# Experts of a two-layer block: routing weights spread over rows by DMA instead of by matmul, and a deeper pipeline of chunks

**Profile.** One profiled execution on the slowest core, in us unless ns is written; L12 is line 12 of the kernel. 1 busy time (PEld: TensorE's weight loads), 2 busy tenths in 40 slices (PEclk: granted clock), 3 DMA queues, 4 the chain that ended last, 5 costly groups with the idle time before them and its releaser, 6 DMA issues.

```text
span 222.2 us, 5247 instructions
## 1 busy us (share of the span) xinstructions
PE 210.8 (95%) x1692; PEld 144.3 (65%) x1692; DVE 168.1 (76%) x389; ACT 152.6 (69%) x684; POOL 109.8 (49%) x168
## 2 busy tenths in 40 slices
PE   7999999999988899999999999999988899999995
PEld 6569962765876455566655565655545478679994
DVE  3385866568558989999999999999985367565664
ACT  2256176538587999999999999999990156343330
POOL 4789138001311687777787777787761430300000
PEclk9999999999999999999999999999999999999999
DMA  5945028907800254496989323330000000000000
GB/s 142 332 110 117 0 73 249 236 17 225 249 3 15 49 137 127 131 215 141 204 170 255 82 76 99 94 96 3 3 3 0 0 3 3 0 0 3 0 0 25
DMA packets 36345, 20.48 MB, mean 92 GB/s; under 512 B 4793, under 2 KB 35166, under 8 KB 36190
## 3 DMA queue, kind: packets, MB, share of 16 engines
q1 hardware_dynamic: 36174, 20.08, 34.6%
q10 hardware_dynamic: 144, 0.07, 0.1%
HBM read 15.55 MB, written 4.33 MB: 89 GB/s over the span
## 4 chain that ended last, share of the span: by engine, by line
PE 42%; POOL 30%; ACT 11%; issue 10%; DVE 3%; DMA 2%; POOLq 1%; SPq 0%; DVEq 0%; ACTq 0%
POOL half L517 16%; POOL quart L524 8%; POOL vs L510 5%; ACT arena L687 4%; PE PS L1432 4%; PE PS L1433 3%; PE PS L1109 3%; PE PS L1074 3%; PE PS L1038 3%; PE PS L1447 3%; PE PS L1208 3%; ACT arena L678 2%; DMA cx<-in_ctx_dram 2%; PE PS L1157 2%; PE PS L1370 2%
## 5 line engine op out<-in xcount | busy, mean ns | idle before, releaser
L914 DVE TENSOR_REDUCE mD<-PS 128x4 fp32r<-128x512 f32 x128 | 82.9, 672 | 4.8 <-PE PS L1289 3.5
L687 ACT ACTIVATE arena<-PS 128x128 f32<-128x128 f32 x256 | 79.1, 474 | 0.0
L687 ACT ACTIVATION_READ_ACCUMULATOR arena<-PS 128x1 f32 x256 | 74.8, 407 | 0.0
L1289 PE MATMUL PS<-qst,kst 128*128 128x512 f32 x128 | 55.2, 434 | 2.4 <-DVE qst L898 1.2
L517 POOL TENSOR_TENSOR half<-arena 128x512 f32<-128x512 f32 x31 | 39.8, 1283 | 27.1 <-ACT arena L678 27.1
L678 ACT ACTIVATE arena<-PS 128x512 f32<-128x512 f32 x64 | 49.9, 779 | 0.0
L1296 PE MATMUL PS<-mD,minus_r 128*128 128x512 f32 x128 | 43.6, 380 | 0.0
L1289 PEld LDWEIGHTS PS<-qst,kst 128*128 128x128 f32 x128 | 23.8, 187 | 25.3 <-ACT arena L687 8.9
L1308 PE MATMUL PS<-arena,vs 128*32 128x256 f32 x512 | 34.3, 385 | 0.8 <-POOL vs L510 0.8
L1296 PEld LDWEIGHTS PS<-mD,minus_r 128*128 128x128 f32 x128 | 24.0, 188 | 3.4 <-DVE mD L914 0.8
L424 POOL TENSOR_TENSOR rstd<-mv,mhalf 128x1 f32<-128x1 f32 x12 | 6.7, 562 | 35.5 <-DVE mv L753 35.5
(11 more groups left out here) (221 smaller groups left out, 350.3 us busy)
## 6 DMA issues: line engine op xcount, KB each, us to landing
kst<-kscr SPq DMA_DIRECT2D x64, 128.0 KB, 2.8
kscr<-khi SPq DMA_DIRECT2D x8, 256.0 KB, 3.1
kscr<-arena SPq DMA_DIRECT2D x8, 256.0 KB, 3.3
cx<-in_ctx_dram SPq DMA_DIRECT2D x4, 256.0 KB, 4.9
cx<-in_ctx_dram SPq DMA_DIRECT2D x1, 1024.0 KB, 7.8
wxq<-in_L_xattn_Wq_dram SPq DMA_DIRECT2D x4, 64.0 KB, 3.5
qst<-qsel SPq DMA_DIRECT2D x16, 16.0 KB
w<-in_L_attn_qkv_w_dram SPq DMA_DIRECT2D x1, 192.0 KB, 3.0
```

The lines of the kernel that those rows point to most:

```text
L687: last = nc.scalar.activation(ex[:, t % TSLOTS, k % G, h, :], PS[:, k % SBANKS, T * h:T * h + T], ACT.Exp, scale=SCALE, accum_out=z[:, t % ...
L914: v.tensor_reduce(mD[:, k % MSLOTS, :], PS[:, k % SBANKS, :].rearrange("p (h t) -> p h t", h=GH), AX.X, ALU.max).then_inc(d_max_ready, 1)
L1289: mm(PS[:, k % SBANKS, :], kst[:, t // 2 % KPAIRS, G * (t % 2) + g, :], qst[:, t // NT, g, :, :].rearrange("p h t -> p (h t)"), start=True ...
```

**Old kernel.**

| what | value |
|---|---|
| median of 3 runs | 223.82 us (223.39 to 224.0) |
| profiled execution, its own time | 223.95 us |
| its span in the trace | 222.2 us |
| TensorE busy, whole span | 210.8 us (95%) |
| VectorE, ScalarE, GpSimd busy | 168.1, 152.6, 109.8 us |
| granted TensorE clock | 1.00 |
| first gate matmul of the experts starts | 193.05 us |
| routing weights (`wTr`) copied by ScalarE | 196.31 to 196.68 us |
| TensorE idle before the spread matmul, waiting for that copy | 0.46 us |
| gate of chunk 3 starts | 197.51 us |
| VectorE starts the last addition to x, after TensorE's last matmul | 219.62 us |
| GpSimd idle behind the last of its constants, waiting for VectorE | 4.39 us |
| load of 128 KB (`kst`), issue to landing, median | 2.8 us |
| load of 32 KB (`wgs`), issue to landing | 1.8 us |

**Reference program.**

```python
logits = x @ Wr + br;  aff = sigmoid(logits)          # x: 256 tokens x 128
top_v, top_i = top_k(aff, 8)
w_full[t, top_i] = top_v / (sum(top_v) + 1e-9)        # 256 x 32, else 0
shared = (silu(x @ Wg_s + bg_s) * (x @ Wu_s + bu_s)) @ Wd_s + bd_s
gate = silu(einsum('th,ehi->eti', x, Wg) + bg)        # 32 experts, i = 64
up   = einsum('th,ehi->eti', x, Wu) + bu
down = einsum('eti,eih->eth', gate * up, Wd) + bd
routed = einsum('te,eth->th', w_full, down)
out = x + shared + routed
```

**Modification.** The routing weights are transposed (32 x 256), copied to SBUF, stored to DRAM as they are, and loaded back in three groups of chunks (1 and 2; 3 to 8; 9 to 16) so that each expert's row of 256 weights lies on 64 partitions: 2 MB in all, in SBUF. `weighed` takes its weights from there and writes in place; the spread matmuls and their 0/1 matrix are gone, and so is the split of the weights into two parts. The freed PSUM banks let six chunks be in flight instead of three, and the hidden rows of all chunks are kept. TensorE does gate and up eight chunks ahead of down; VectorE does `gated` of chunks 0 to 8, then `weighed` of chunk 1, then per `gated` two `weighed`.

```diff
--- before.py
+++ after.py
@@ -43,6 +43,10 @@
 KPAIRS = 3
 MSLOTS = 8
 CHUNKS = B * NT // 4
+FBANKS = 6
+FAHEAD = 8
+GATES = 3
+W_LOADS = [(0, 2), (2, 8), (8, 16)]
 K_BANK = [5, 6, 4, 5, 6, 4, 5, 6]
 V_BANK = [4, 5, 6, 4, 5, 4, 6, 7]
 K_DVE = 2
@@ -62,6 +66,7 @@
             return ctx.enter_context(nc.semaphore(name))
 
         PS = ctx.enter_context(nc.psum_tensor("PS", [128, 8, 512], F32))
+        wscr = nc.dram_tensor("wscr", [E, B * T], F32, kind="Internal").ap()
         kscr = nc.dram_tensor("kscr", [2, B * NT, D, 128], F32, kind="Internal").ap()
 
 
@@ -76,7 +81,6 @@
         pick = sb("pick", [128, 128], F32R)
         minus_r = sb("minus_r", [128, 128], F32R)
         oddq = sb("oddq", [128, 1])
-        spread_r = sb("spread_r", [128, CH, 2, I], F32R)
 
 
         x = sb("x", [T, B, D])
@@ -98,7 +102,7 @@
         wus = sb("wus", [D, I])
         wds = sb("wds", [I, D])
         wd = sb("wd", [128, CH, D])
-        bd = sb("bd", [128, D])
+        bd = sb("bd", [E, D])
         rowb = sb("rowb", [128, 8, D])
         RB_V0, RB_O0, RB_F, RB_XV, RB_XO, RB_V1, RB_O1, RB_DS = range(8)
         brb = sb("brb", [128, E])
@@ -165,11 +169,10 @@
         wsum = sb("wsum", [T, B])
         wrt = sb("wrt", [T, B, E])
         wfull = sb("wfull", [T, B, E])
-        wp = sb("wp", [T, B, 2, E], F32R)
-        wTr = sb("wTr", [128, B, T], F32R)
-        sg = arena[:, 0:2 * B * T].rearrange("p (n t) -> p n t", n=2)
-        h1 = arena[:, 2 * B * T:4 * B * T].rearrange("p (n t) -> p n t", n=2)
-        hh = arena[:, 4 * B * T:7 * B * T].rearrange("p (n t) -> p n t", n=3)
+        weT = sb("weT", [E, B, T])
+        sg = arena[:, 0:GATES * B * T].rearrange("p (n t) -> p n t", n=GATES)
+        hidden = arena[:, GATES * B * T:(GATES + CH + 1) * B * T].rearrange("p (n t) -> p n t", n=CH + 1)
+        w_rows = big[:, :].rearrange("p (c t) -> p c t", c=CH)
 
 
         k_parts = [(khi[:, n, :], klo[:, n, :]) for n in range(4)]
@@ -298,9 +301,9 @@
         f_gate_up_ready = sem("f_gate_up_ready")
         f_silu_ready = sem("f_silu_ready")
         f_gated_ready = sem("f_gated_ready")
-        f_spread_ready = sem("f_spread_ready")
+        f_weights_stored = sem("f_weights_stored")
+        f_rows_loaded = [sem(f"f_rows_loaded{n}") for n in range(len(W_LOADS))]
         f_weighed_ready = sem("f_weighed_ready")
-        f_down_ready = sem("f_down_ready")
         f_sum_ready = sem("f_sum_ready")
         out_stored = sem("out_stored")
 
@@ -379,8 +382,7 @@
                     load_keys(n)
                 if n == 1:
                     sp.wait_ge(v_rows_ready, CHUNKS)
-                    sp.dma_start(bd[0:E, :], a["L1_ffn_bd"]).then_inc(ld["moe2"], 16)
-                    sp.dma_start(bd[E:2 * E, :], a["L1_ffn_bd"]).then_inc(ld["moe2"], 16)
+                    sp.dma_start(bd[:, :], a["L1_ffn_bd"]).then_inc(ld["moe2"], 16)
                     sp.dma_start(wr[:, :], a["L1_ffn_Wr"]).then_inc(ld["moe2"], 16)
                     sp.dma_start(wgs[:, :], a["L1_ffn_Wg_s"]).then_inc(ld["moe2"], 16)
                     sp.dma_start(wus[:, :], a["L1_ffn_Wu_s"]).then_inc(ld["moe2"], 16)
@@ -398,6 +400,14 @@
                     sp.dma_start(wu[:, :, :], a["L1_ffn_Wu"].rearrange("e h i -> h e i")).then_inc(ld["moe"], 16)
                 if n == 10:
                     sp.dma_start(wd[:, :, :], a["L1_ffn_Wd"].rearrange("(c u) i h -> (u i) c h", u=2)).then_inc(ld["moe"], 16)
+            sp.wait_ge(f_weightsT_ready, 1)
+            sp.dma_start(wscr, weT[:, :, :].rearrange("e b t -> e (b t)")).then_inc(f_weights_stored, 16)
+            sp.wait_ge(f_weights_stored, 16)
+            for n, (first, end) in enumerate(W_LOADS):
+                for u in range(2):
+                    sp.dma_start(w_rows[I * u:I * u + I, first:end, :],
+                                 wscr.rearrange("(c u) t -> u c t", u=2)[u, first:end, :].partition_broadcast(I)
+                                 ).then_inc(f_rows_loaded[n], 16)
             sp.wait_ge(x_ready, 5 * B + 1)
             sp.dma_start(out[0], x[:, 0, :]).then_inc(out_stored, 16)
             sp.wait_ge(out_stored, 16 * B)
@@ -462,13 +472,6 @@
             link(nc.gpsimd.memset(oddq[:, :], 0.0))
             link(nc.gpsimd.memset(oddq[32:64, :], 1.0))
             link(nc.gpsimd.memset(oddq[96:128, :], 1.0))
-            link(nc.gpsimd.memset(spread_r[:, :, :, :].bitcast(F32), 0.0))
-            for base in (0, -E):
-                link(nc.gpsimd.affine_select(out=spread_r[:, :, :, :], in_=spread_r[:, :, :, :].bitcast(F32), compare_op=ALU.not_equal,
-                                             fill=1.0, base=base, pattern=[[-2, CH], [-1, 2], [0, I]],
-                                             channel_multiplier=1))
-            link(nc.gpsimd.memset(wTr[2 * E:128, :, :].bitcast(F32), 0.0))
-            link(nc.gpsimd.memset(bd[2 * E:128, :], 0.0))
             nc.gpsimd.memset(onesm[:, :, :], 1.0).then_inc(consts_pool_ready, 1)
             gp.wait_ge(consts_pool_ready, 3)
 
@@ -720,17 +723,18 @@
 
             def silu(n):
                 act.wait_ge(f_gate_up_ready, n + 1)
-                if n >= 2:
-                    act.wait_ge(f_gated_ready, n - 1)
+                if n >= GATES:
+                    act.wait_ge(f_gated_ready, n - GATES + 1)
                 rows = 128 if n else I
                 gate_bias = V_BG + n - 1 if n else V_GS
-                nc.scalar.activation(sg[0:rows, n % 2, :], PS[0:rows, 2 * (n % 3), 0:B * T], ACT.Silu,
+                nc.scalar.activation(sg[0:rows, n % GATES, :], PS[0:rows, n % FBANKS, 0:B * T], ACT.Silu,
                                      bias=vcol[0:rows, gate_bias:gate_bias + 1]).then_inc(f_silu_ready, 1)
 
             silu(0)
+            silu(1)
             act.wait_ge(f_weightsT_psum_ready, 1)
-            nc.scalar.copy(wTr[0:2 * E, :, :], PS[0:2 * E, 7, 0:B * T].rearrange("p (b t) -> p b t", b=B)).then_inc(f_weightsT_ready, 1)
-            for n in range(1, CH + 1):
+            nc.scalar.copy(weT[:, :, :], PS[0:E, 7, 0:B * T].rearrange("p (b t) -> p b t", b=B)).then_inc(f_weightsT_ready, 1)
+            for n in range(2, CH + 1):
                 silu(n)
             act.wait_ge(x_ready, 5 * B + 2)
             act.dma_start(out[1], x[:, 1, :]).then_inc(out_stored, 16)
@@ -996,29 +1000,30 @@
             v.reciprocal(wsum[:, :], wsum[:, :])
             link(v.scalar_tensor_tensor(wrt[:, :, :], rest[:, :, :], 0.0, aff[:, :, :], ALU.is_lt, ALU.mult))
 
-            v.tensor_tensor(wfull[:, :, :], wrt[:, :, :], wsum[:, :, None].broadcast_to([T, B, E]), ALU.mult)
-            link(v.tensor_tensor(wp[:, :, 0, :], wrt[:, :, :], wsum[:, :, None].broadcast_to([T, B, E]), ALU.mult))
-            v.tensor_tensor(wp[:, :, 1, :], wfull[:, :, :], wp[:, :, 0, :].bitcast(F32), ALU.subtract).then_inc(f_weights_ready, 1)
+            v.tensor_tensor(wfull[:, :, :], wrt[:, :, :], wsum[:, :, None].broadcast_to([T, B, E]), ALU.mult).then_inc(f_weights_ready, 1)
+
             def gated(n):
                 rows = 128 if n else I
                 up_bias = V_BU + n - 1 if n else V_US
                 dve.wait_ge(f_silu_ready, n + 1)
-                dst = h1[:, n % 2, :] if n else hh[0:I, 0, :]
-                v.scalar_tensor_tensor(dst, PS[0:rows, 2 * (n % 3), B * T:2 * B * T], vcol[0:rows, up_bias:up_bias + 1],
-                                       sg[0:rows, n % 2, :], ALU.add, ALU.mult).then_inc(f_gated_ready, 1)
+                v.scalar_tensor_tensor(hidden[0:rows, n, :], PS[0:rows, n % FBANKS, B * T:2 * B * T], vcol[0:rows, up_bias:up_bias + 1],
+                                       sg[0:rows, n % GATES, :], ALU.add, ALU.mult).then_inc(f_gated_ready, 1)
 
             def weighed(n):
                 dve.wait_ge(f_gated_ready, n + 1)
-                dve.wait_ge(f_spread_ready, n)
-                if n >= 3:
-                    dve.wait_ge(f_down_ready, n - 2)
-                v.tensor_tensor(hh[:, n % 3, :], PS[:, 2 * (n % 3) + 1, 0:B * T], h1[:, n % 2, :],
-                                ALU.mult).then_inc(f_weighed_ready, 1)
-
-            gated(0)
-            for n in range(1, CH + 1):
+                for load, (first, end) in enumerate(W_LOADS):
+                    if n - 1 == first:
+                        dve.wait_ge(f_rows_loaded[load], 32)
+                v.tensor_tensor(hidden[:, n, :], hidden[:, n, :], w_rows[:, n - 1, :], ALU.mult).then_inc(f_weighed_ready, 1)
+
+            for n in range(FAHEAD + 1):
                 gated(n)
-                weighed(n)
+            weighed(1)
+            for n in range(FAHEAD + 1, CH + 1):
+                gated(n)
+                for k in (2 * (n - FAHEAD), 2 * (n - FAHEAD) + 1):
+                    if k <= CH:
+                        weighed(k)
             dve.wait_ge(x_bias_ready, 5)
             for b in range(B):
                 dve.wait_ge(f_sum_ready, b + 1)
@@ -1414,29 +1419,23 @@
             norm_T(4)
             keep_clock(wT[:, 0, :], 2)
```

(42 more changed lines are left out.)

**Effect.** New time over old: 1.0051, so slower.

| | before | after |
|---|---|---|
| median, 5 runs each | 223.49 us | 224.68 us |
| ratio, 95% interval | | 1.0051 [1.0037, 1.0065] |
| profiled execution, its own time | 223.95 us | 224.68 us |
| span | 222.2 us | 222.9 us |
| experts: first gate matmul to the addition to x | 193.05 to 219.62, 26.57 us | 192.66 to 220.41, 27.75 us |

The change made the kernel slower by 0.5%, 1.19 us. The stage it acts in grew by 1.18 us. The profiled execution of before was one of its slower ones, and its earlier part, which the change does not touch except for constants, is 0.39 us longer; so the spans differ by 0.7 us only.

What follows compares the result with a forecast made beforehand. TensorE was taken to set the pace in the last 29 us; 3.8 us of new waits against 1.9 us of spread matmuls and some 1.4 us saved at the start gave +0.5 us: 224.4 us, range 223.1 to 226.0.

Steps and rivals of the forecast that it cites:

- +0.5 us for the stage: Experts' stage: last matmul ends near 220.1 us against 219.6, with 3.8 us of new waits against 1.9 and some 1.4 saved.
- TensorE bounds the stage and the spread matmul costs 0.12 us: Last 29 us: TensorE sets the pace; the spread matmul between up and down costs 0.12 us, 1.9 us over 16 chunks.
- the wait for ScalarE's copy of the weights is filled: Start of the experts: TensorE's 0.46 us wait for ScalarE's copy of the weights is filled with chunks 3 to 5.
- VectorE's order stalls TensorE at down(1), down(2) and down(4): Behind gate_up(8): TensorE idles 1.7 us before down(1), another 1.7 at down(2), 0.4 at down(4); 3.8 us of new waits.
- The forecast's way to a faster kernel: Weighing without a PSUM operand is quicker, the two long waits 1 us each instead of 1.7: 222.9 us; chance of faster 0.20.
- the rows arrive in time, with little slack for chunk 9: First loads land near 202 us, before chunk 1 is weighed at 203.5; all 2 MB near 211 to 213, chunk 9 wanted near 213.
- the 1.4 us saved at the start: Start of the experts: some 1.4 us saved by the copy's wait, a later down(0) and bias matmuls in a gap.
- the constants dropped on GpSimd give nothing: GpSimd: dropping constants gives nothing, since it waits 4.39 us for VectorE after them.

**Why the prediction was right in direction and half the size.**

**The main cause.** The change made the kernel slower by 1.19 us. It takes 0.12 us of TensorE work off each of 16 chunks, but lets TensorE run out of work twice for 1.58 us and once for 0.26 us, because VectorE's in-order list puts the weighing of chunk 1 behind `gated` of chunk 8, and of chunk 2 behind `gated` of chunk 9, which TensorE's own last matmuls have yet to feed. With each slower restart the waits cost 3.75 us. With nothing moved but four `weighed` in VectorE's list the kernel took 0.9935 of the time of the kernel before (222.47 against 223.85 us, side by side), where the change takes 1.0051 of it (224.68 against 223.49 us). With the store and the loads of the weights taken out (the products then lack the routing weights) and VectorE's order kept it took 224.78 us, no less than the change; so late rows are not the cause.

**Forecast and outcome.** The forecast was 224.4 us (223.1 to 226.0), 0.6 above the 223.82 known then, with +0.5 us for the stage. The time came out at 224.68 us against a median of 223.49 for the kernel before; the stage grew by 1.18 us. That the time came within 0.28 us of the forecast is in part luck: the kernel before measured 0.33 us less in five executions than in the three known then, which hid half of the miss in the stage. Timed again beside the other runs the kernel before took 223.85 us in 15 executions, and against that the rise is 0.83 us; the stage is firmer, with 27.75 us in two traces of the change's order.

**That TensorE bounds the stage and the spread matmul costs 0.12 us: right.** In the steady stretch gate to gate went from 1.43 to 1.31 us, 1.9 us for 16 chunks.

**That the wait for ScalarE's copy of the weights is filled: right, and worth more than the 0.46 us read.** Matmuls of chunks 3 to 5 now run there. The kernel before (L1459 is the transposes, L1438 spread, L1466 the bias matmuls, L1447 with 64 rows down(0)):

```profile
195.89 0.38 PE L1459 MATMUL PS<-ident,wp 128*64 128x128 f32 x2
196.72 0.50 PE L1438 MATMUL PS<-wTr,spread_r 128*128 128x256 f32 x2 [0.46 <-ACT wTr L732]
197.07 0.61 PE L1466 MATMUL PS<-bd,wTr 128*128 128x128 f32 x4
...
198.59 0.71 PE L1447 MATMUL PS<-wds,arena 64*128 64x128 f32 x4
199.22 0.70 PE L1432 MATMUL PS<-xnT,cxT 128*128 128x256 f32 x2
199.76 0.59 PE L1433 MATMUL PS<-xnT,cxT 128*128 128x256 f32 x2
```

By starts, the transposes before the wait began at 195.89 us and the next matmul at 196.72; two transposes take 0.22 us in the changed kernel (195.50 to 195.72), so 0.61 us were idle, and the two spread matmuls behind took 0.35 us instead of 0.24. The profile's idle figure leaves out the time in which a pipeline runs out and starts again: 0.72 us in all.

**That VectorE's order stalls TensorE at down(1), down(2) and down(4), 3.8 us in all: right.** Measured were 1.58, 1.58 and 0.26 us, and 0.11 us of slower restart behind each, 3.75 us together. With the order put right and no store and loads of the weights, the stage became 3.74 us shorter. The forecast's way to a faster kernel, waits of 1 us each because weighing without a PSUM operand is quicker, did not open: weighing took 417 ns against 424. (Its price of 222.9 us also lay outside the stated range.)

**That the rows arrive in time, with little slack for chunk 9: in time, but the place of the little slack was wrong.** The store took 1.5 us and the first loads 2.9 us to land. Without all of them the stage took the same 27.75 us. The last load landed near 210.1 us (issued at 201.1, 9.0 us to land) and chunk 9 was weighed at 213.0, 2.9 us later; the second pair, with chunk 3, landed near 206.1 and chunk 3 was weighed at 207.0, 0.9 us later. It was in time only because VectorE asked late: with chunk 3 asked for earlier, its rows landed at 205.48 us, when its down was due at 204.84, and 1.31 us of the 3.74 were lost again. The queue issues the six loads one by one, 3.98 us for all, and the two loads of the second pair took 5.1 and 6.3 us to land.

**The step that failed: the 1.4 us saved at the start.** They were put together from the copy's wait, down(0) and the bias matmuls, with 0.44 us for a block of four matmuls; measured was 0.61 us (0.72 for the wait, 0.28 at the end of the stage, less 0.39 for the bias matmuls). The change also cut the bias matmuls from 128 rows to 32. That costs 0.39 us: 0.10 before them, 0.19 in them, 0.10 behind them; with zeros padded back to 128 rows the stage took 27.36 us instead of 27.75. down(0), on 64 rows, has the same surcharge, with 0.63 us for its four matmuls in the profile before (198.59 to 199.22) and 0.64 after. It stands in both kernels, so it changes nothing between them; but the forecast took 0.44 us for the block in the changed kernel and held the result against the measured end of the kernel before, which has the surcharge. The two surcharges of 0.39 us each make up the 0.8 us that the saving was short: gate_up(8) ended 9.91 us behind the first gate, where the forecast's 202.2 us meant 9.15.

**The balance.** -1.92 (spread matmuls) - 0.72 (wait for the copy) - 0.28 (in the kernel before, the last down waited that long for its `weighed`; now it does not: its weight loads stood idle for 0.28 us before 219.02) + 3.75 (VectorE's order) + 0.39 (bias on 32 rows) = +1.22 us, against 1.18 measured.

**That the constants dropped on GpSimd give nothing: open.** GpSimd waited 4.39 us for VectorE behind them in the kernel before. The experts start 0.39 us earlier in the trace of the change (192.66 against 193.05 us). The traces of two variants with the same constants start them at 192.31 and 192.88 us, so such starts scatter by over 0.5 us; yet all five traces without the 0/1 matrix start earlier than the one with it. No run here puts the constants back alone.

**What to carry to other kernels.**

When one engine runs ahead of another by a fixed number of chunks, walk every engine's list, not only the one that was deepened: a lead of eight on TensorE is worth little if VectorE's list places the first product for down behind the eighth chunk of its own input. The consumer's item belongs in the list at the place where its inputs are ready, here right behind `gated` of chunk 6, which made the kernel 0.6% faster than the one before instead of 0.5% slower. And when a stall is removed, look at what it was hiding, since a transfer that had slack may become the next wait.

**What the runs showed of the hardware that was not expected.**

In this kernel a block of fp32 matmuls on 32 contraction rows, between matmuls on 128 rows, was dearer on TensorE than the same block padded with zeros to 128. Four matmuls of 128 columns took 0.63 us on 32 rows and 0.44 us on 128, and the matmuls on both sides lost 0.10 us each. The weight loads themselves were as long (185 ns on 32 rows, 191 ns on 128); the groups show 0.3 us in which the weight loads of the 32-row block stood idle, and 0.1 in the padded one. The timelines show where: the weight loads of the 32-row block began at 198.40 us, with its matmuls (198.41), those of the padded block at 197.91, ahead of its matmuls (198.13). The Trainium skill, page "TensorEngine Tiling (Array Packing)", section "Key Properties", says that a change of the tiling mode drains TensorE. By that rule such a block pays twice, on entry and on leaving, and the trace agrees for the rows: 0.10 us on either side. It does not show such a cost at every change of shape: the transposes on 128 rows and 32 columns took 0.22 us and the gate behind them 0.43, as in a row of equal blocks. The 0.19 us within the block are a measurement of this case, and no run separates how much of either is a drain.

Taking the PSUM operand away from VectorE's fp32 multiplication of 128 x 256 gave 7 ns (424 to 417 ns). The forecast's way to the faster side had rested on it.

The queue of SyncE needed 0.61 to 0.65 us to issue one load of 128 to 512 KB with 1 KB pieces, 3.98 us for six, against 0.31 us for the 32 KB store.
